# Masking attention scores in the score banks in place of a product for the non-neighbours

### What is the reference?

```python
scores = jnp.einsum('nhd,mhd->nhm', q, k) / np.sqrt(HEAD)
adj = jnp.zeros((N, N), jnp.float32).at[edge_index[0], edge_index[1]].set(1.0)
scores = jnp.where(adj[:, None, :] == 0, -1000000000.0, scores)
attn = jax.nn.softmax(scores, axis=1)
attn_out = jnp.einsum('nhm,mhd->nhd', attn, v).reshape(N, D_OUT)
```

### Which lines change?

A mask in bf16, 2^120 at non-edges and 0 at edges, is made by GpSimd in place of the 1/8 matrix. TensorE multiplies it with an identity into each score bank (2 heads by 256 columns) ahead of the scores, which accumulate onto it: 2^120 plus any score is 2^120, all heads of a non-edge are equal, and their weights come out as 1/8. The product `others_out` and the edge multiply (`share`) go. The subtraction is done in two halves, each releasing two banks. In units 0 to 5 VectorE weighs heads 0 to 5 of the slot order and GpSimd the other two, one unit behind its sums.

```diff
+SHARED_HEADS = 6
+SHARED_UNITS = 2 * (N // P) - 2
+ABSORBING = 2.0 ** 120
...
+            pool.wait_ge(x_ready, 2 * NB)
+            for b in range(NB):
+                pool.tensor_scalar(MASK[:, b, :], A_DS[:, b, :], 0.0, ABSORBING, ALU.is_equal,
+                                   ALU.mult).then_inc(mask_ready, 1)
             pool.wait_ge(loads["bo2"], 16)
             for b in range(NB):
-                pool.wait_ge(x_ready, NB + b + 1)
                 resid(RB[:, b, :], X[:, b, :], "bo2")
-            for b in range(NB):
-                pool.tensor_scalar(NADJ[:, b, :], A_DS[:, b, :], 0.0, 1.0 / H, ALU.is_equal,
-                                   ALU.mult).then_inc(notadj_ready, 1)
...
                 pool.tensor_tensor(t[:, 0, :], t[:, 0, :], t[:, 1, :], ALU.add).then_inc(soft_sum, 1)
+                if 1 <= u <= SHARED_UNITS:
+                    e = sT[:, (u - 1) % 4, SHARED_HEADS:H, :]
+                    pool.wait_ge(inverse_ready, u)
+                    pool.tensor_tensor(e, e, sum_tree[:, (u - 1) % 2, 3, :].rearrange("p (h n) -> p h n", h=1).broadcast_to(
+                        [P, H - SHARED_HEADS, UN]), ALU.mult).then_inc(pool_weighed, 1)
...
-                dve.tensor_tensor(sT[:, u % 4, :, :], ring_all[:, :, :].rearrange("p r (i n) -> p (r i) n", n=UN),
-                                  top.rearrange("p (h n) -> p h n", h=1).broadcast_to([P, H, UN]),
-                                  ALU.subtract).then_inc(dve_emptied, H // 2)
+                for r in range(0, R, 2):
+                    dve.tensor_tensor(sT[:, u % 4, 2 * r:2 * r + 4, :],
+                                      ring_all[:, r:r + 2, :].rearrange("p r (i n) -> p (r i) n", n=UN),
+                                      top.rearrange("p (h n) -> p h n", h=1).broadcast_to([P, H // 2, UN]),
+                                      ALU.subtract).then_inc(dve_emptied, 2)
...
-                e = sT[:, u % 4, :, :]
+                heads = SHARED_HEADS if u < SHARED_UNITS else H
+                e = sT[:, u % 4, 0:heads, :]
                 dve.wait_ge(inverse_ready, u + 1)
-                link(dve.scalar_tensor_tensor(out=share, in0=edges_of(u), scalar=0.0, in1=sum_tree[:, u % 2, 3, :],
-                                              op0=ALU.is_gt, op1=ALU.mult))
-                dve.tensor_tensor(e, e, share.rearrange("p (h n) -> p h n", h=1).broadcast_to([P, H, UN]),
-                                  ALU.mult).then_inc(soft_ready, 1)
+                dve.tensor_tensor(e, e, sum_tree[:, u % 2, 3, :].rearrange("p (h n) -> p h n", h=1).broadcast_to(
+                    [P, heads, UN]), ALU.mult).then_inc(soft_ready, 1)
...
-            def others_out(u):
-                m, half = u % NB, u // NB
-                wait_emptied(pe, ("V2", m))
-                pe.wait_ge(notadj_ready, m + 1)
-                for j in range(H // 2):
-                    nc.tensor.matmul(out_of(j, half), cols(VB, m, j), NADJ[:, m, half * UN:(half + 1) * UN],
-                                     start=(m == 0 and j % 2 == 0), stop=False, skip_group_check=True)
...
             def scores(u):
                 m, n = u % NB, slice(u // NB * UN, (u // NB + 1) * UN)
+                pe.wait_ge(mask_ready, m + 1)
                 for p in range(0, H // 2, 2):
                     pair = [claim(("ST", u, p)), claim(("ST", u, p + 1))]
+                    for t in pair:
+                        nc.tensor.matmul(t.rearrange("p (i n) -> p i n", n=UN), ident_16[:, :],
+                                         MASK[:, m, n].rearrange("p (i n) -> p i n", i=1).broadcast_to([P, 2, UN]),
+                                         start=True, stop=False, skip_group_check=True)
...
                             last = nc.tensor.matmul(t[:, i * UN:(i + 1) * UN], KB[r, h // 2, m * P:(m + 1) * P],
-                                                    QB[r, h // 2, n], start=True, stop=True)
+                                                    QB[r, h // 2, n], start=False, stop=True,
+                                                    skip_group_check=True)
...
                 scores(u)
-                others_out(u)
                 if u < NB:
                     later_queries(u)
```

More of the change, by code:

```diff
@@ L190, in gnn_program @@
         sum_tree = G[:, 9216:11264].rearrange("p (s h n) -> p s h n", s=2, h=4)
-        share = G[:, 11264:11520]
-        NADJ = HH
+        MASK = HH[:, 0:2, :].rearrange("p b n -> p (b n)").bitcast(BF16).rearrange("p (b n) -> p b n", n=N)
         FT = WA[:, 1:3, :, :].rearrange("p w f n -> p (w f) n")
@@ L345, in gnn_program @@
         inverse_ready = sem("inverse_ready")
-        notadj_ready = sem("notadj_ready")
+        mask_ready = sem("mask_ready")
+        pool_weighed = sem("pool_weighed")
         out_stored = sem("out_stored")
@@ L535, in _ @@
                     pool.wait_ge(soft_ready, u - 1)
+                    pool.wait_ge(pool_weighed, u - 1)
                 e, t = sT[:, u % 4, :, :], sum_tree[:, u % 2, :, :]
@@ L1158, in _ @@
                                   ALU.add).then_inc(dve_emptied, 1)
-            def edges_of(u):
-                return A_DS[:, u % NB, u // NB * UN:(u // NB + 1) * UN]
             def center(u):
@@ L1191, in _ @@
             dve.wait_ge(soft_exp, NU)
+            dve.wait_ge(pool_weighed, SHARED_UNITS)
             e, t = sT[:, (NU - 1) % 4, :, :], sum_tree[:, (NU - 1) % 2, :, :]
@@ L1466, in out_of, with heads_out @@
                 return bank[2 * half + j // 2][:, j % 2 * UN:(j % 2 + 1) * UN]
-            def others_out(u):
+            def heads_out(u):
                 m, half = u % NB, u // NB
                 wait_emptied(pe, ("V2", m))
-                pe.wait_ge(notadj_ready, m + 1)
-                for j in range(H // 2):
-                    nc.tensor.matmul(out_of(j, half), cols(VB, m, j), NADJ[:, m, half * UN:(half + 1) * UN],
-                                     start=(m == 0 and j % 2 == 0), stop=False, skip_group_check=True)
-            def heads_out(u):
-                m, half = u % NB, u // NB
                 pe.wait_ge(soft_ready, u + 1)
+                pe.wait_ge(pool_weighed, min(u + 1, SHARED_UNITS))
                 for h in range(H):
@@ L1481, in heads_out @@
                                             VB[:, m, h * HD:(h + 1) * HD], sT[:, u % 4, UNIT_HEADS.index(h), :],
-                                            start=False, stop=(m == NB - 1), skip_group_check=True)
+                                            start=(m == 0 and h // 2 % 2 == 0), stop=(m == NB - 1),
+                                            skip_group_check=True)
                     if m == NB - 1 and h % 4 == 3:
```

### What did one profiled run look like?

One profiled execution on the slowest core, in us unless ns is written; L12 is line 12 of the kernel. 1 busy time (PEld: TensorE's weight loads), 2 busy tenths in 40 slices (PEclk: granted clock), 3 DMA queues, 4 the chain that ended last, 5 costly groups with the idle time before them and its releaser, 6 DMA issues.

```text
span 507.6 us, 6860 instructions
## 1 busy us (share of the span) xinstructions
PE 461.6 (91%) x2185; PEld 280.3 (55%) x2185; DVE 318.0 (63%) x652; ACT 186.0 (37%) x361; POOL 149.4 (29%) x157
## 2 busy tenths in 40 slices
PE   5999999997879999989999998878798899999995
PEld 2532376665659996434444456755543786444432
DVE  7789999899787784886225103688998400357115
ACT  4399566755367742111102022342422231012010
POOL 4099044333440052312004400645526200013000
PEclk9999999999779999998999999999999899999999
DMA  7800000000071017341400110000004000000002
GB/s 256 279 0 1 1 3 1 1 3 1 2 287 46 1 48 286 125 151 56 145 0 0 35 49 0 1 1 0 0 2 165 1 0 1 0 1 0 1 0 83
DMA packets 13601, 25.80 MB, mean 51 GB/s; under 512 B 896, under 2 KB 1280, under 8 KB 13568
## 3 DMA queue, kind: packets, MB, share of 16 engines
q1 hardware_dynamic: 13568, 25.38, 14.3%
HBM read 24.33 MB, written 1.05 MB: 50 GB/s over the span
## 4 chain that ended last, share of the span: by engine, by line
PE 65%; DVE 26%; ACT 4%; issue 3%; DVEq 1%; DMA 0%; POOL 0%; POOLq 0%; SPq 0%; ACTq 0%
PE ring L1221 30%; PE banks L1400 6%; PE ring L1227 4%; PE banks L1340 4%; DVE G L1166 4%; DVE G L1172 4%; DVE HH L893 3%; DVE G L1183 3%; PE banks L1512 3%; PE ring L1512 3%; PE ring L1259 2%; PE ring L1347 2%; PE ring L1496 2%; PE ring L1323 2%; PE ring L1310 2%
## 5 line engine op out<-in xcount | busy, mean ns | idle before, releaser
L1221 PE MATMUL ring<-G,WA 128*128 128x512 f32 x160 | 71.9, 605 | 3.1 <-ACT WA L573 2.5
L503 POOL TENSOR_TENSOR RB<-X,vec 128x512 f32<-128x512 f32 x16 | 21.1, 1324 | 149.9 <-DVE X L1063 111.8
L1221 PEld LDWEIGHTS ring<-G,WA 128*128 128x128 f32 x160 | 30.4, 194 | 39.5 <-issue 36.8
L467 POOL TENSOR_TENSOR A_SD<-A_SD,HH 128x128 f32 x64 | 32.7, 511 | 56.3 <-ACT HH L633 47.8
L1340 PE MATMUL banks<-RB,WB 128*128 128x128 f32 x256 | 45.5, 304 | 0.0
L1067 DVE TENSOR_TENSOR HH<-ring,RB 128x512 f32<-128x512 f32 x14 | 9.6, 685 | 54.8 <-PE ring L1221 54.8
L587 ACT ACTIVATE sd<-mv,eps 128x1 f32<-128x1 f32 x32 | 9.4, 294 | 86.9 <-DVE mv L1043 86.9
L1166 DVE TENSOR_REDUCE G<-ring 128x256 f32<-128x2048 f32 x8 | 18.3, 2292 | 30.1 <-PE ring L1496 29.9
L1340 PEld LDWEIGHTS banks<-RB,WB 128*128 128x128 f32 x256 | 37.0, 206 | 0.0
L573 ACT ACTIVATE WA<-ring 128x512 f32<-128x512 f32 x40 | 23.2, 590 | 35.7 <-PE ring L1227 35.7
L537 POOL TENSOR_TENSOR G<-G 128x1024 f32<-128x1024 f32 x7 | 16.5, 2352 | 54.0 <-ACT G L709 35.9
(11 more groups left out here) (197 smaller groups left out, 927.7 us busy)
## 6 DMA issues: line engine op xcount, KB each, us to landing
WA<-in_wqkv SPq DMA_DIRECT2D x2, 1024.0 KB, 8.5
WB<-in_wo SPq DMA_DIRECT2D x2, 1024.0 KB, 6.6
WC<-in_w SPq DMA_DIRECT2D x2, 1024.0 KB, 7.7
G<-in_w SPq DMA_DIRECT2D x1, 2048.0 KB, 10.8
G<-in_w SPq DMA_DIRECT2D x2, 1024.0 KB, 6.9
WA<-in_xT SPq DMA_DIRECT2D x4, 256.0 KB, 5.0
WA<-in_wqkv SPq DMA_DIRECT2D x4, 256.0 KB, 5.2
vec<-in_g SPq DMA_DIRECT2D x4, 256.0 KB, 7.9
```

Of the source, the lines that this page charges most:

```text
L467: pool.tensor_tensor(win, win, cnt_g[:, q, :, :], ALU.add).then_inc(group_added, 1)
L1221: last = nc.tensor.matmul(t[:, :], lhs(k), rhs_(k), start=(k == 0), stop=(k == n_k - 1))
```

### How fast was the old version?

| what | value |
|---|---|
| median of 3 runs (lowest to highest) | 509.13 us (508.53 to 509.41) |
| span of the profiled execution | 507.6 us |
| busy over the span: TensorE, VectorE, ScalarE, GpSimd | 91%, 63%, 37%, 29% |
| first score product to last weighing (stage of the change) | 310.3 to 381.9 us |
| maximum over the heads, L1166, x8 | 2292 ns each |
| subtraction, L1172, x8 | 2292 ns each |
| product for the non-neighbours, L1473, from 353 to 368 us | 1.99 us per unit |
| products of the heads with the values, L1480 | 1.95 us per unit |
| maximum to maximum from unit 4 to 5, 5 to 6, 6 to 7 | 344.03, 351.52, 359.01, 366.50 us |

### What happened to the run time?

Slower: a run takes 0.73% more time than it did.

The kernel became slower: 510.95 us median against 508.53 us (17 executions of each), a ratio of 1.0073 with a 95% interval of 1.0047 to 1.0099 (the two medians alone differ by 0.5%). Among the 17 executions of the changed kernel one was of a slower state and is left out of the ratio.

What follows compares the result with a forecast made beforehand. VectorE was taken to bound the attention units, except between units 3 and 4. Gains of 2.8, 0.4, 0.65 and 0.8 us against losses of 0.85, 1.05 and perhaps 0.5 gave about 2.6 us net: 506.5 us, range 503.6 to 509.2.

Steps and rivals of the forecast that it cites:

- the masks and scores would be ready just behind VectorE's shortened weighing: Between attention units: the second pair becomes ready just after the shortened weighing, eating another 0.1 us, leaving about 0.7 us gain per unit.
- its 0.5 for the clock: Transition from unit 3 to 4: perhaps 0.5 us more lost at the lower clock, besides 1.05 us.
- gives TensorE idle time, not a shorter path: Across the attention units: removing the non-neighbour product from TensorE was claimed to leave idle time and shorten no path.
- the strongest way to the slower side: Several attention units: TensorE idles longer, its clock falls, masks and scores delay each maximum, ending near 512 us; slower: chance 0.10.
- The masks' size: TensorE, each attention unit: four bf16 mask products at 0.21 us each, 0.85 us per unit, also delaying unit 0 by 0.85.
- the second pair is ready only about 1.85 us behind the subtraction: Between attention units: the second pair's readiness on TensorE, placed just after VectorE's shortened weighing.
- the later ones: Transitions 2 to 3 and 4 to 7: four were to gain 0.7 us each, 2.8 us together.
- the first two, forecast to gain 0.2: The two transitions without weighing: a gain of 0.2 us each, 0.4 us together.
- The weighing of six heads: VectorE's weighing of 1536 elements: 1.76 us, 0.53 us less than the 2292 ns for 2048 elements.
- The transition from unit 3 to 4: Path through ScalarE's exponential, query eviction and scores, with weighing off it: loses 1.05 us, perhaps 0.5 more at the lower clock.
- The end: Last weighings on VectorE: the last loop weighing gains 0.65 us and the two final weighings 0.8 us.

### Why was the prediction wrong?

Forecast was a gain of 2.6 us, to 506.5 us; measured was a loss, 510.95 us against 508.53. Two steps failed: that the masks and scores would be ready just behind VectorE's shortened weighing, and that idle time on TensorE costs at most about 0.5 us. The main cause is on TensorE and has two halves. The larger: the mask products lie between the subtraction and the next maximum, and taking them out shortened the attention stage (first product of unit 0's scores to last product with the values) by 4.95 us at full clock, which is all that the lighter work of VectorE had brought and more. The smaller: removing the non-neighbour product, which never was on the path, left TensorE idle, and its clock fell to 1.2 GHz just as the masks and scores of unit 4 had to run: with a useless product of the same size put back, the stage was 2.74 us shorter (73.49 against 76.23 us) and about as long as before the change (73.60); the medians of the time differ by as much (508.22 against 510.95 us). Each stage length is of one traced execution.

At full clock the account is this, an estimate from the traces. The stage before would have been 72.45 us (73.60 less the 1.15 us by which unit 4's scores were slow), the changed one without masks is 68.54 us, a gain of 3.9, and with masks 73.49 us, a loss of 1.0. The clock took 1.15 us before and 2.74 us after, which adds 1.6; together 2.6 us, the measured lengthening of the stage. Against the forecast, whose terms add up to a gain of 2.25 us with its 0.5 for the clock, the stage missed by 4.9 us: about 3.0 lie in TensorE's masks and scores at full clock, 1.1 in the clock and 0.7 in the weighing beside GpSimd.

Point by point (a transition is the time from the start of one unit's maximum over the heads to the next unit's):

- **The removed product "gives TensorE idle time, not a shorter path".** That it shortens nothing was right; the failed step is that the lower clock costs 0.5 us at most. The masks and scores behind the wait for the queries took 6.06 us against 3.30 at full clock in unit 1, a loss of 2.76; before, the fall cost 3.17 less 2.02, 1.15 us. The clock's part of the loss is thus 1.6 us in this trace. The product's removal done alone in the old kernel lengthened its stage by 2.60 us and its time by 0.53%. The forecast named this as the strongest way to the slower side, with a chance of 0.10 for every slower outcome together; it spoke of several units, and in the traced execution of the changed kernel it was one.
- **The masks' size, estimated at 0.85 us per unit from a quarter of the fp32 time.** Measured 1.13 us, and the scores, cut into two runs of eight records, 2.17 us in place of 2.02. Unit 0's maximum began 1.29 us later, not 0.85.
- **The overlap: "the second pair is ready only about 1.85 us behind the subtraction".** It was ready 2.3 us behind it, and the next maximum began 2.41 us behind: the first pair's masks and scores begin 0.14 us after the first half of the subtraction and take 1.65 us, so the second pair's start 0.67 us after the second half has ended and take another 1.65. The 0.45 us more are the 0.28 of the masks and the 0.15 of the scores. So TensorE, not VectorE, set the transitions at 7.17 us, and the later ones gained 0.33 to 0.34 us each (the last 0.17), not 0.7; the first two, forecast to gain 0.2, lost 0.22. This is the larger of the two failed steps.
- **The weighing of six heads, forecast at 1.76 us.** The size was right for VectorE alone: 1757 ns with GpSimd's weighing taken out. Beside GpSimd's it was 2304 ns on average. Taking GpSimd's weighing out shortened the stage by 0.73 us, mostly at its end, so this is a smaller cause; without the masks it would be the next limit.
- **The transition from unit 3 to 4, where the scores wait for the last query columns, forecast to lose 1.05 us, with 0.5 more for the clock.** It lost 2.96: masks, split scores and subtraction 1.35, clock 1.61.
- **The end, forecast to gain 1.45 us.** It gained 0.88, since the last weighing in the loop took 2.69 us; with GpSimd's weighing taken out the gain was 1.44.

The Trainium skill, TensorE: Matmul & The Clock Gate, "What's actually happening", states that the clock has two levels and that the same kernel can run a different number of its products at the lower one from run to run. The traces agree with the first: 342 to 348 us stands at 0.50 and 332 to 338 at 1.00. For the second, executions of the kernel before had mean granted clocks from 0.974 to 0.990, with spans from 507.6 to 502.9 us, which fits it. Also, with the masks of unit 4 moved ahead of the wait the clock fell in unit 1, up to which no instruction had changed. What of TensorE's earlier work made it fall in one execution and not in the next stays open: an idle time of 2.33 us ahead of unit 4 left the clock at its upper level in the changed kernel with the useless product and without masks, one of 2.19 us did not in the kernel before. How many executions of the changed kernel fall in one place or in several is not known either, as only one was traced.

### What carries over to other kernels?

Work put on an engine between the release of a buffer and its next consumer lies on the path if that consumer has nothing longer to do, however idle the engine is on average; count it from the release to the next consumer, and for a split release add up both halves of the queue. Before a product that is off the path is taken out of a TensorE stage that waits often, ask what keeps its clock up: here 2 us of off-path work per unit was worth 2.7 us. When an elementwise multiplication is given to GpSimd to relieve VectorE, look at what VectorE does meanwhile: beside a multiplication of VectorE with both inputs in SBUF, up to 0.93 us was handed back here.

### What did the runs show of the hardware that was not expected?

- VectorE's multiplication of two SBUF operands was held up by almost the whole time that it shared with GpSimd's multiplication (0.88 us shared, 0.73 longer; 1.07 shared, 0.93 longer), while GpSimd's own stayed at 1.26 to 1.28 us. In all five overlaps of the changed kernel GpSimd's had begun first; the other order was not measured.
- A bf16 product of 512 columns cost 0.27 to 0.30 us here in pairs between fp32 products, not the 0.21 us that a quarter of an fp32 one's 0.87 us would make.
- Cutting 16 score records into two groups of eight with two mask records ahead of each raised them from 2.02 to 2.17 us.
